# Reordering the setup of a fused two-block diffusion-transformer kernel ahead of its branch

**Trace summary.** The page is one execution under the profiler, slowest core; times in us unless marked ns, Lnnn a source line. Parts: engine busy times, 40 slices in busy tenths (PEclk is TensorE's granted clock), DMA queues, the critical chain, the costliest instruction groups (busy, mean ns, idle before and its releaser), DMA issues.

```text
span 992.6 us, 18802 instructions
## 1 busy us (share of the span) xinstructions
PE 893.8 (90%) x7940; PEld 532.4 (54%) x7941; DVE 584.1 (59%) x1216; ACT 419.2 (42%) x523; POOL 146.5 (15%) x267
## 2 busy tenths in 40 slices
PE   5689899788889899999998999999998999998976
PEld 3466455444445455655665556645654456646645
DVE  3465787756767665556687755567646565651110
ACT  1133442223443265368333675367323775381220
POOL 3211221111112112101122211001210002010010
PEclk7699999999999799999998999999999999999989
DMA  8350000000000000010010000000000000000000
GB/s 283 106 170 2 1 2 2 1 1 1 2 2 1 1 1 1 1 44 2 1 44 1 1 1 2 17 7 1 2 22 1 1 2 2 22 1 22 1 21 25
DMA packets 15388, 20.35 MB, mean 21 GB/s; under 512 B 856, under 2 KB 13378, under 8 KB 15298
## 3 DMA queue, kind: packets, MB, share of 16 engines
q1 hardware_dynamic: 15055, 19.01, 5.8%
q10 hardware_dynamic: 243, 0.07, 0.0%
HBM read 14.88 MB, written 4.19 MB: 19 GB/s over the span
## 4 chain that ended last, share of the span: by engine, by line
PE 73%; DVE 13%; ACT 7%; issue 2%; POOL 0%; DVEq 0%; ACTq 0%
PE ps L1802 11%; PE ps L1781 10%; PE ps L1112 8%; PE ps L1055 8%; PE ps L1203 8%; PE ps L1339 8%; PE ps L1147 7%; DVE neg_max L1070 5%; ACT arena L1128 4%; PE ps L1050 3%; PE ps L1308 2%; PE ps L1116 2%; PE ps L1106 2%; DVE tile_max L1250 1%; DVE arena L1277 1%
## 5 line engine op out<-in xcount | busy, mean ns | idle before, releaser
L1070 DVE TENSOR_REDUCE neg_max<-ps 128x16 f32<-128x1232 f32 (+1 forms) x96 | 165.3, 1722 | 98.1 <-PE ps L1055 97.5
L1128 ACT ACTIVATE arena<-ps 77x1024 f32<-77x1024 f32 (+1 forms) x128 | 123.8, 1018 | 186.4 <-PE ps L1116 186.2
L1157 DVE STREAM_TRANSPOSE arena<-ps 128x512 f32<-128x512 f32 x96 | 68.4, 712 | 108.4 <-PE ps L1147 108.2
L1781 PE MATMUL ps<-arena,w 128*128 128x512 f32 x256 | 122.9, 612 | 7.8 <-ACT arena L1319 7.5
L1802 PE MATMUL ps<-w_gated,arena 128*128 128x256 f32 x512 | 115.7, 382 | 5.0 <-ACT arena L1787 5.0
L1802 PEld LDWEIGHTS ps<-w_gated,arena 128*128 128x128 f32 x512 | 95.7, 190 | 25.1 <-issue 11.2
L1128 ACT ACTIVATE arena<-ps,key_bias 77x1024 f32<-77x1024 f32 x64 | 67.6, 1105 | 83.3 <-PE ps L1116 83.2
L1112 PE MATMUL ps<-arena,k_ctx_all 32*77 32x256 f32 x1024 | 81.0, 402 | 13.1 <-DVE neg_max L1070 12.2
L1319 ACT ACTIVATE arena<-ps,affine 128x512 f32<-128x512 f32 x64 | 46.3, 774 | 102.4 <-PE ps L1308 93.2
L1781 PEld LDWEIGHTS ps<-arena,w 128*128 128x128 f32 x256 | 45.9, 193 | 56.2 <-issue 48.7
L1810 DVE TENSOR_TENSOR arena<-arena,ps 128x256 f32<-128x256 f32 x32 | 13.5, 422 | 103.6 <-PE ps L1802 100.7
(11 more groups left out here) (158 smaller groups left out, 1256.5 us busy)
## 6 DMA issues: line engine op xcount, KB each, us to landing
out<-arena SPq DMA_DIRECT2D x8, 512.0 KB, 2.9
arena<-in_x SPq DMA_DIRECT2D x4, 512.0 KB, 4.2
arena<-in_x SPq DMA_DIRECT2D x2, 1024.0 KB, 7.0
w<-in_mlp_W SPq DMA_DIRECT2D x2, 1024.0 KB, 10.7
w_gated<-in_adaLN_W SPq DMA_DIRECT2D x1, 1536.0 KB, 12.4
arena<-in_mask SPq DMA_DIRECT2D x1, 1024.0 KB, 11.8
arena<-in_adaLN_W SPq DMA_DIRECT2D x1, 768.0 KB, 13.2
w_qkv<-in_qkv_W SPq DMA_DIRECT2D x1, 768.0 KB, 8.2
```

The source lines that it names most:

```text
L1070: nc.vector.tensor_reduce(peaks[:, self.n % 2, h, :, :, 2 * m:2 * m + 2], ps[:, 0:GROUPS, 0:4 * self.keys].rearrange("p i (t s k) -> p i t ...
L1128: nc.scalar.activation(weights_e[0:self.keys, o % 2, 2 * pair:2 * pair + 2] .rearrange("p i s q -> p (i s q)"), ps[0:self.keys, 2 * pair:2 ...
L1157: nc.vector.transpose(out_t[:, o % 2], ps[:, 4, :]).then_inc(out_read.sem, 1)
L1781: last = nc.tensor.matmul(bank_of(self.unit), w_1[:, c, self.f * P:(self.f + 1) * P], xT_mlp[:, c, :], start=(c == 0), stop=(c == C - 1))
```

**Old kernel.**

| | before |
|---|---|
| time, median of 3 runs | 1000.52 us (994.96 to 1003.22) |
| profiled execution | 994.8 us, span 992.6 us |
| TensorE (PE) busy | 893.8 us, 90% of the span |
| VectorE (DVE) busy | 584.1 us, 59% |
| ScalarE (ACT) busy | 419.2 us, 42% |
| GpSimd (POOL) busy | 146.5 us, 15% |
| mean granted TensorE clock | 0.962 of full speed |
| PE busy, first five of 40 slices, in tenths | 5, 6, 8, 9, 8 |
| granted clock, first five slices, in tenths | 7, 6, 9, 9, 9 |

**Computes.**

```python
def first(x_q, x_kv, t_vec, ...):                 # cross attention to the context
    xq, xkv = ada_ln(x_q, t_vec, Wss_q, bss_q), ada_ln(x_kv, t_vec, Wss_kv, bss_kv)
    #   ada_ln: (1 + scale) * layernorm(x) + shift;  scale, shift = silu(t_vec) @ W_ss + b_ss
    q = xq @ Wq + bq;  k, v = split(xkv @ Wkv + bkv)
    return x_q + softmax(q @ k.T / sqrt(16)) @ v @ Wp + bp

def second(x, cond, tokens, ...):
    shifts, scales, gates = split(cond @ adaLN_W + adaLN_b)         # nine rows
    x = x + gate_1 * (attention(rope(qkv(norm(x))), attn_mask) @ attn_out_W)
    x = x + gate_2 * (attention(cq(norm(x)), ck(tokens), cv(tokens), ctx_mask) @ co_W)
    return x + gate_3 * mlp(norm(x))

out = second(first(x, ctx, cond), cond, ctx)
```

**Change tried.**

- The condition gets its own semaphore, its load is issued first on ScalarE's queue, and its transposes are a piece of their own (`Condition`), apart from those of the vectors (`Vectors`). The context mask goes to SyncE's queue behind the mask, with its own semaphore.
- Ahead of the branch the pieces take turns on five banks (5, 6, 7, 3, 4) in place of three. `keep_three_lanes()` returns to three before the branch.
- The order of the setup changes on all engines: on VectorE the first norm and the condition come before the constants; the bias row `bv_spread` moves behind the branch.
- The three maximum steps of the first attention stand in a row, ahead of `begin`. The second uses banks 4 to 7, so it doesn't wait for the first one's reduction; `begin` waits until it is reduced.
- The second half's transposes (`norms[1][0].turn`) and queries (`norms[1][1]`) move into the loop, and two `Modulate` pieces move to later places.
- The warm-up matmuls go from 10 + 8 to 8 + 6 + 3.

```diff
-FIRST_COUNT = 16 * (len(VEC_ROWS) + 2)
+FIRST_COUNT = 16 * len(VEC_ROWS)
...
+        cond_loaded = signal("cond_loaded")
+        seen_loaded = signal("seen_loaded")
...
-        units = [0]
+        lane_banks, uses, lanes, next_lane = (5, 6, 7, 3, 4), [0] * 5, [5], [0]
 
         def take():
-            units[0] += 1
-            return (units[0] - 1) % 3, (units[0] - 1) // 3
+            lane = next_lane[0] % lanes[0]
+            next_lane[0] += 1
+            uses[lane] += 1
+            return lane, uses[lane] - 1
+
+        def keep_three_lanes():
+            lanes[0], next_lane[0] = 3, 0
 
         def bank_of(unit):
-            return ps[:, 5 + unit[0], :]
+            return ps[:, lane_banks[unit[0]], :]
...
+            def max_bank(self, k):
+                return GROUPS if self.n == 0 and k == 1 else 0
+
             def max_scores(self, pe, k):
                 h, m, step = k // 2, k % 2, 4 * self.n + k
                 if step >= 3:
                     pe.wait_ge(exp_done.sem, 2 * (step - 3) + 2)
-                elif step:
-                    pe.wait_ge(max_taken.sem, step)
+                elif step == 2:
+                    pe.wait_ge(max_taken.sem, 1)
...
-                width = 2 * self.keys
+                width, bank = 2 * self.keys, self.max_bank(k)
...
-                        last = nc.tensor.matmul(ps[:, i, t * width:(t + 1) * width], self.q[rows, m, at:at + P],
+                        last = nc.tensor.matmul(ps[:, bank + i, t * width:(t + 1) * width], self.q[rows, m, at:at + P],
...
-                nc.tensor.transpose(bank[:, 0:N_VEC], vec_in, ident[0:N_VEC, 0:N_VEC])
-                for c in range(C):
-                    last = nc.tensor.transpose(bank[:, N_VEC + c * B:N_VEC + (c + 1) * B],
-                                               cond_in[:, c * P:(c + 1) * P], ident[0:B, 0:B])
-                last.then_inc(filled[self.unit[0]].sem, 1)
+                nc.tensor.transpose(bank[:, 0:N_VEC], vec_in, ident[0:N_VEC, 0:N_VEC])\
+                    .then_inc(filled[self.unit[0]].sem, 1)
 
             def dve(self, dve):
                 bank = bank_of(self.unit)
                 dve.wait_ge(first_loaded.sem, FIRST_COUNT)
                 wait_full(dve, self.unit)
-                nc.vector.tensor_copy(cond_t, bank[:, N_VEC:N_VEC + C * B].rearrange("p (c b) -> p c b", c=C))\
-                    .then_inc(silu_step.sem, 1)
                 nc.vector.tensor_copy(vec[:], bank[:, 0:N_VEC]).then_inc(evicted[self.unit[0]].sem, 1)
+
+        class Condition(Piece):
+            def pe(self, pe):
+                self.unit = take()
+                pe.wait_ge(const_loaded.sem, 32)
+                pe.wait_ge(cond_loaded.sem, 16)
+                for c in range(C):
+                    last = nc.tensor.transpose(bank_of(self.unit)[:, c * B:(c + 1) * B], cond_in[:, c * P:(c + 1) * P],
+                                               ident[0:B, 0:B])
+                last.then_inc(filled[self.unit[0]].sem, 1)
+
+            def dve(self, dve):
+                wait_full(dve, self.unit)
+                nc.vector.tensor_copy(cond_t, bank_of(self.unit)[:, 0:C * B].rearrange("p (c b) -> p c b", c=C))\
+                    .then_inc(evicted[self.unit[0]].sem, 1)
...
-                act.wait_ge(silu_step.sem, 1)
+                wait_evicted(act, condition)
...
+        condition = Condition()
+        before_branch += [condition, silu, first_norm_now.stats, first_norm_now.center, first_norm_now.turn, ctx_norm.stats,
+                          modulate, vectors, ctx_norm.center, ctx_norm.turn, *first_queries, first_keys, bp_spread,
+                          bp_spread.rows]
+        begin += [bv_spread, bv_spread.rows, first_norm_now.bias, ctx_values[0, 0], norms[1][0].stats, norms[1][0].center,
+                  norms[1][0].bias, attends[0].turns[0]]
+        put(0, 0, norms[1][0].turn)
+        put(0, 1, *norms[1][1])
         put(0, 0, MaskBias())
         put(0, 0, other_keys[0])
-        put(0, 1, Modulate(1, 8, 6))
+        put(0, 3, Modulate(1, 8, 6))
         put(0, 2, other_keys[1], seen_now)
-        put(0, 3, Modulate(2, 14, 6))
+        put(0, 6, Modulate(2, 14, 6))
...
-                def warm_up(n):
+                def warm_up(n, bank=0):
                     for _ in range(n):
-                        nc.tensor.matmul(ps[:, 4, :], rows_1[:, 0, 0:P], rows_1[:, 0, :], start=True, stop=True)
+                        nc.tensor.matmul(ps[:, bank, :], rows_1[:, 0, 0:P], rows_1[:, 0, :], start=True, stop=True)
                 pe.wait_ge(warm.sem, 1)
-                warm_up(10)
-                vectors.pe(pe)
                 warm_up(8)
+                condition.pe(pe)
+                warm_up(6)
                 first_norm_now.turn.pe(pe)
                 modulate.pe(pe)
+                vectors.pe(pe)
                 ctx_norm.turn.pe(pe)
-                bp_spread.rows.pe(pe)
                 first_queries[0].pe(pe)
-                bv_spread.rows.pe(pe)
+                first_queries[1].pe(pe)
+                first_keys.pe(pe)
                 pe.wait_ge(list_step.sem, 6)
                 nc.tensor.transpose(ps[0:T, 0, 0:P], tile_any, ident).then_inc(list_turn.sem, 1)
-                first_queries[1].pe(pe)
+                bp_spread.rows.pe(pe)
                 pe.wait_ge(list_step.sem, 7)
                 nc.tensor.matmul(ps[0:T, 1, 0:1], constant("before")[0:T, :], tiles[0:T, 1:2], start=True, stop=True)\
                     .then_inc(list_turn.sem, 1)
-                first_keys.pe(pe)
+                warm_up(3, bank=2)
...
+                load(sp, ctx_bytes, a["ctx_mask"].rearrange("(o b) k -> o b k", o=1).to_broadcast([P, B, LC]), seen_loaded)
...
+                load(act, cond_in, a["cond"], cond_loaded)
                 for name, (at, n) in VEC_ROWS.items():
                     load(act, vec_in[at:at + n, :], a[name].rearrange("(j p) -> j p", p=P), first_loaded)
-                load(act, cond_in, a["cond"], first_loaded)
-                load(act, ctx_bytes, a["ctx_mask"].rearrange("(o b) k -> o b k", o=1).to_broadcast([P, B, LC]), first_loaded)
                 silu.act(act)
-                bp_spread.act(act)
                 first_norm_now.turn.act(act)
-                bv_spread.act(act)
                 ctx_norm.turn.act(act)
                 for query in first_queries:
                     query.act(act)
+                bp_spread.act(act)
...
-                constants.dve(dve)
                 first_norm_now.stats.dve(dve)
-                vectors.dve(dve)
+                condition.dve(dve)
                 silu.dve(dve)
                 first_norm_now.center.dve(dve)
+                constants.dve(dve)
                 ctx_norm.stats.dve(dve)
+                vectors.dve(dve)
+                modulate.dve(dve)
                 ctx_norm.center.dve(dve)
-                modulate.dve(dve)
-                bp_spread.rows.dve(dve)
...
-                bv_spread.rows.dve(dve)
+                first_keys.dve(dve)
...
-                first_keys.dve(dve)
+                bp_spread.rows.dve(dve)
                 dve.wait_ge(list_turn.sem, 3)
                 nc.vector.tensor_copy(tile_list[0:1, :], ps[0:1, 2, 0:1 + T]).then_inc(list_step.sem, 1)
+        keep_three_lanes()
...
+                    for k in range(3):
+                        attends[0].max_scores(pe, k)
+                    pe.wait_ge(max_taken.sem, 2)
...
+                    attends[0].parts(pool, 0)
                     for piece in begin:
                         piece.pool(pool)
-                    for k in range(3):
-                        if k == 1:
-                            attends[0].parts(pool, 0)
-                        for piece in beside[k]:
-                            piece.pool(pool)
```

More of the change, by code:

```diff
@@ L192, in build @@
         out_read = signal("out_read")
-        filled = [signal("filled_0"), signal("filled_1"), signal("filled_2")]
-        evicted = [signal("evicted_0"), signal("evicted_1"), signal("evicted_2")]
+        filled = [signal(f"filled_{lane}") for lane in range(5)]
+        evicted = [signal(f"evicted_{lane}") for lane in range(5)]
         key_copied = signal("key_copied")
@@ L895, in build @@
         va_self = area(29952, 512).rearrange("p (h d) -> p h d", h=NH)
-        early_loads = [mask_loaded, const_loaded, first_loaded, ss_loaded, ctx_loaded, ada_loaded, x_first[0], x_first[1],
+        early_loads = [mask_loaded, const_loaded, cond_loaded, seen_loaded, first_loaded, ss_loaded, ctx_loaded, ada_loaded, x_first[0], x_first[1],
                        w_loaded["q"], w_loaded["kv"], w_loaded["p"]]
@@ L1049, in max_scores @@
                         for i in range(GROUPS):
-                            nc.tensor.matmul(ps[:, i, t * width:(t + 1) * width], mask_one[:, of],
+                            nc.tensor.matmul(ps[:, bank + i, t * width:(t + 1) * width], mask_one[:, of],
```

(34 more changed lines are left out.)

**Predicted.** TensorE (90% busy) was taken to bound the kernel as a whole, but not where the change acts. 9 + 8 - 5.6, about 11.5 us, and a little more off the 1000.5 us median gave 988 us, range 980 to 995.

**After the run.** Change in run time: -1.4%.

| | before | changed | ratio, 95% interval |
|---|---|---|---|
| first series, median | 997.61 us (6 runs) | 983.2 us (980.91 to 983.79, 6 runs) | 0.9858 (0.9831 to 0.9885) |
| second series, median | 994.69 us (7 runs) | 985.52 us (983.26 to 986.51, 4 runs) | 0.9897 (0.9857 to 0.9936) |

The changed kernel is faster in both series. The mean of the two ratios is 0.9878, 12 us of 996. The profiled spans are 992.6 us before and 980.7 us after, 11.9 us apart.

What follows compares the result with a forecast made beforehand.

Steps and rivals of the forecast that it cites:

- The first centring near 8.5 us, the list near 29 us, 9 us sooner: Ahead of the branch: centring 5 to 6 us sooner, the tile list at about 29 us instead of 38.12.
- The part that was put down to the three banks: Ahead of the branch: 3 to 4 us from context keys and spreads no longer waiting behind one another for banks.
- List to first scores in 9 to 10 us instead of 18: Behind the branch: three maximum steps in a row, second half's transposes and queries moved away; 8 us less.
- The moved transposes and queries come back as 5.6 us in the loop: In the loop, where TensorE is nearly full: the moved TensorE work costs 5.6 us again.
- The clock: Main risk, early in the loop: half speed could cost 15 us or more, ending at about 1005 us.
- The sum: Whole kernel: 9 us ahead of the branch plus 8 behind it less 5.6 in the loop, about 11.5 us.
- The warned-of case: First 20 us of the loop at half speed: 15 us or more lost, kernel slower at about 1005 us.
- the 12.5 taken off: Whole kernel: a little more than the sum of about 11.5 us, taken from the median of 1000.5 us.

**Why the prediction was right, but for the clock.**

**The main cause is the shorter setup ahead of the branch, above all the condition that no longer waits for the small vectors and the context mask.** With the new setup alone the kernel took 988.9 us beside 995.0, ratio 0.9928, half or more of the change's 0.9858 (0.9897 in a second series). With the loads of the condition and the context mask put last again in the changed kernel, and the condition waiting for all of them, the list that the branch reads came at 33.4 us, where four traces with the condition first have 28.0 us in the mean: 5.4 us of the 9 that the setup had won were gone. The ratio was 0.9926; in time that is a loss of 6.8 us against the first series and of 2.9 us against the second, and the latter is within the intervals. How the rest of the setup's gain divides between the order on VectorE and the five banks was not tried.

- *The first centring near 8.5 us, the list near 29 us, 9 us sooner.* Right. The part that was put down to the three banks, 3 to 4 us, agrees in size with the 3.6 us that the late condition leaves, but no run shows that the banks are its cause. Centring began at 8.01 us. The old setup ended at 38.1 and 35.9 us in two traces, the new one at 26.7, 27.6, 27.6 and 30.0 us in four, 9.0 us sooner by the means.
- *List to first scores in 9 to 10 us instead of 18.* Right: 8.6 and 9.1 us in two traces of the changed kernel, instead of 17.9.
- *The moved transposes and queries come back as 5.6 us in the loop.* Right. The first stretch of the loop, from the first scores to its sixth step, was 59.2 and 59.6 us long in two traces with the moved work and 8.3 us at half clock, and 53.1 us in the kernel before with 6.4 us at half clock. Less 0.9 us for the clock, by the price below, that leaves 5.4 us. The 5.6 us were read off a trace in which the transposes ran at half clock; in the changed kernel transposes and queries took 1.3 and 3.7 us, so 5.0 us of work cost 5.4.
- *The clock.* The sum had no term for it, only a warning, and this is the step that was incomplete. In the changed kernel the first stretch ran at a clock of 0.87, 16.4 us of it at half clock, instead of 0.94. The same code took 63.2 us in both traces of it, and 59.4 us in the mean of two kernels that differ from it only in the setup (one with the condition late, one without warm-up matmuls) and ran it at 0.93, 8.3 us of it at half clock. Each us at half clock costs 3.8/8.1 = 0.47 us there (two other pairs of traces give 0.38 and 0.51), so the 10 us more of it gave back an estimated 4.7 us that the sum didn't count. The warned-of case, 15 us or more lost for 20 us at half clock, was priced too high: 16.4 us at half clock came, 10 of them new, and by these prices even 20 new ones cost 8 to 10 us. The Trainium skill, "TensorE: Matmul & The Clock Gate", section "Terms", puts the penalty of throttled time at the time times (1 - K/N), one half at half clock; the traces' 0.38 to 0.51 lie near it or below.
- *Taken back elsewhere.* The front was won by 19.8 us in the profiled pair rather than 17, and another 3.1 us fell away between 109 and 342 us of the kernel before. That piece of the loop took 232.8 to 232.9 us in three traces (the kernel before, the new setup alone, the changed kernel without warm-up matmuls) and 229.8 to 230.3 us in the five others, so it isn't the change's alone. It goes with the half clock too: the three slower ones hold 20.3 to 20.5 us of it in that piece, the five others 13.7 to 17.1. Near its end the clock was low for 10.2 us on end in the kernel before and for 3.4 us in the changed one, at the same place of the loop (first row before, second changed; the clock is the third number from the end, 0.57 and 0.86):

```profile
323.00:335.00 12.00, 10.36 (x72) 5.59 (x73) 6.46 (x16) 2.11 (x2) 1.02 (x1) 0.57 0.00 1
313.26:325.26 12.00, 10.66 (x84) 6.14 (x88) 8.45 (x19) 2.11 (x2) 1.94 (x5) 0.86 0.00 1
```

  What sets where the clock falls was not tried. The sum of 11.5 us came out (11.9 us in the spans) because these and the clock's price in the first stretch cancelled, and that was luck.
- *988 us against a measured 983.2 us.* Of the gap, 2.9 us is the kernel before, whose median was 1000.5 us in three runs and 997.6 in six, and 1.9 us is the gain, 14.4 us by the first series' medians instead of the 12.5 taken off. By those of the second series, in which the changed kernel took 985.5 us, it is 9.2 us. Over 37 runs of the kernel before (none of the first series), its span falls from 997.9 us where the granted clock is 0.957 or less (10 runs) to 991.4 us where it is 0.965 or more (6 runs), so part of a difference of this size can be the clock's. The mean clock was 0.9605 in those 37 runs and 0.9655 in the ten of the changed kernel, 10.8 us less at half clock by spans of 993.7 and 981.6 us; at the (997.9 - 991.4) / (89.2 - 66.4) = 0.29 us for each us of these two groups that is an estimated 3 us of the 12.

The new order behind the branch is worth less: alone it gave 992.8 us beside 995.0, ratio 0.9967. It starts the scores 9 us sooner and then pays with the moved work and with more half clock. It needs the moved work, though: with the transposes and queries put back ahead of the scores in the changed kernel, the ratio was 0.9966, since the first scores began at 50.1 instead of 36.2 us.

The warm-up matmuls don't make the gain: without the 17 warm-up matmuls the kernel took 985.1 us beside 985.5 for the changed kernel in the same series.

**What to carry to other kernels.**

When several small loads share one semaphore, find which consumer is first on the chain and give it its own semaphore and the head of its queue; here the condition, 4 KB, waited for a context mask of 38.5 KB that it doesn't need, and that held back the whole setup by more than 5 us. Work that is moved out of a stretch where the engine waits into one where it is full comes back (5.4 us here), so count only the waiting that is left behind. Before the gain of a shorter front is added up, look where the half clock lies in the trace: in the full loop each us of it cost 0.4 to 0.5 us, and it had been left out of the sum.

**What was not expected of the hardware.**

- TensorE's clock fell where the engine was nearly full. In the changed kernel it was busy for 8.00 of the 8 us from 40 us at a clock of 1.00 and for 7.45 of the next 8 us at 0.97, and from 56 to 64 us the clock was 0.50:

```profile
40.00:48.00 8.00, 8.00 (x62) 4.10 (x61) 5.23 (x15) 2.88 (x5) 4.61 (x6) 1.00 0.72 224
48.00:56.00 8.00, 7.45 (x86) 5.09 (x84) 6.26 (x22) 2.19 (x4) 0.00 (x0) 0.97 0.86 301
56.00:64.00 8.00, 7.37 (x64) 4.43 (x64) 4.74 (x11) 3.33 (x4) 3.27 (x5) 0.50 0.01 4
```

  The Trainium skill, "TensorE: Matmul & The Clock Gate", section "What's actually happening", says that throttled is the default state and that activity releases it. In these rows the engine was active nearly throughout and the clock fell all the same; the busy share doesn't show why.
- The granted clock of a stretch can be missing. Without the warm-up matmuls it reads 1.00 up to 29.76 us, but the eight first transposes took 1.97 us, where they took 1.41 us behind the warm-up, and the scale matmuls took 6.96 us. The record of the clock begins only at 23.7 us in that trace, and at 17 us in those of the late condition and of the new order alone, whose first windows read 0.90; the durations of matmuls are the better witness early in a program.
